# Last turn of a layer's attention: output transposes and projections moved to its second half, the MLP unit's transposes moved behind the third pair

### What does this kernel compute?

```python
def layer(x, c):
    sh1, sc1, g1, sh2, sc2, g2 = split(silu(c) @ W_ada + b_ada, 6)
    h = layernorm(x) * (1 + sc1) + sh1
    q, k, v = heads(h @ W_qkv + b_qkv)
    attn = softmax(q @ k.T * hd ** -0.5)
    x = x + g1 * ((attn @ v) @ W_proj + b_proj)
    h = layernorm(x) * (1 + sc2) + sh2
    return x + g2 * (gelu(h @ W_fc1 + b_fc1) @ W_fc2 + b_fc2)
```

### What does the change do?

On TensorE, the MLP unit's transposes move from behind the inexact scores of pair 4 to behind those of pair 5. The transposes of the previous batch's output and both of its projections leave the first half (and the fixed places in the second) and go between the pairs of a new function for the last turn's second half, and the two `fc1` pieces there move later. On ScalarE the last turn's modulations stand one pair later, the last of them behind the first half's output copy, and the copy of the transposed output stands behind the exponential of pair 4. On VectorE the two gated updates of x move into the second half, around the layer norm's statistics of the MLP's next units.

```diff
@@ scalar, first_half
                     for p in (1, 2, 3):
                         exponential(b, p)
-                        if b == B - 1:
-                            prepare(b, p - 1)
+                        if b == B - 1 and p > 1:
+                            prepare(b, p - 2)
+                    if b and b < B - 1:
+                        output_transposed(b - 1 + l * B)
+                    half_out(b, 0)
                     if b == B - 1:
-                        half_out(b, 0)
-                    if b:
-                        output_transposed(b - 1 + l * B)
-                    if b < B - 1:
-                        half_out(b, 0)
+                        prepare(b, KM)
@@ scalar, second_half
                     if inside:
                         exponential(b, 4)
+                        if not more:
+                            output_transposed(b - 1 + l * B)
@@ vector, second_half
                     if not more:
                         rests_of_h(units_m[l] + 1, 1, 0)
+                        update(b - 1, 0)
                         ln_stats(CT, CT)
                         ln_moments(CT)
+                        update(b - 1, 1)
                         ln_newton(CT)
...
-                    if b > 0:
+                    if b > 0 and more:
                         update(b - 1, 1)
@@ tensor, first_half
                     scores(b, 4)
-                    if last:
-                        pe.wait_ge(s["t_lo"], (l + 1) * B * 4)
-                        next_h(b)
                     if b:
                         output(before, 0)
                     values(b, 0)
                     pair_scores(b, 2)
                     scores(b, 5)
+                    if last:
+                        next_h(b)
                     if b:
                         output(before, 1)
                     pair_scores(b, 3)
                     scores(b, 6)
-                    if last:
-                        values(b, 1)
-                        scores(b, 7)
-                        pe.wait_ge(s["n_hi"], units_m[l] + CB)
+                    if b and not last:
+                        pe.wait_ge(s["t_lo"], (b + l * B) * 4 + 4)
                         output_transpose(before)
-                    else:
-                        if b:
-                            pe.wait_ge(s["t_lo"], (b + l * B) * 4 + 4)
-                            output_transpose(before)
-                        values(b, 1)
-                        scores(b, 7)
-                    if b:
+                    values(b, 1)
+                    scores(b, 7)
+                    if b and not last:
                         project(before, 0)
                     maxima(b, 1)
+
+                def last_half(b):
+
+                    pair_scores(b, 4)
+                    pe.wait_ge(s["n_hi"], units_m[l] + CB)
+                    output_transpose(b - 1 + l * B)
+                    pair_scores(b, 5)
+                    project(b - 1 + l * B, 0)
+                    pair_scores(b, 6)
+                    values(b, 2)
+                    fc1(FIRST[l], 0)
+                    pair_scores(b, 7)
+                    project(b - 1 + l * B, 1)
+                    fc1(FIRST[l], 1)
+                    values(b, 3)
@@ tensor, second_half
-                    elif not more:
-                        fc1(FIRST[l], 0)
                     if inside:
                         pair_scores(b, 5)
-                    if not more:
-                        project(b - 1 + l * B, 1)
-                        pair_scores(b, 6)
-                        values(b, 2)
-                        pair_scores(b, 7)
-                        fc1(FIRST[l], 1)
-                        values(b, 3)
-                        return
@@ tensor, the turns
                     first_half(b)
-                    second_half(b)
+                    if b < B - 1:
+                        second_half(b)
+                    else:
+                        last_half(b)
```

### What did one profiled run look like?

The page is one execution under the profiler, slowest core; times in us unless marked ns, Lnnn a source line. Parts: engine busy times, 40 slices in busy tenths (PEclk is TensorE's granted clock), DMA queues, the critical chain, the costliest instruction groups (busy, mean ns, idle before and its releaser), DMA issues.

```text
span 1858.1 us, 32750 instructions
## 1 busy us (share of the span) xinstructions
PE 1703.9 (92%) x13313; PEld 1404.8 (76%) x13313; DVE 1186.5 (64%) x3411; ACT 794.0 (43%) x1360; POOL 20.3 (1%) x37
## 2 busy tenths in 40 slices
PE   8768976999989998999989988999899999999998
PEld 4456855777768986777769876777678999999997
DVE  6788946677765656777756656777754644745434
ACT  2000014555544543555545444555553444544432
POOL 1300000000000000000000000000000000000000
PEclk9999998999989997999989988999999999999999
DMA  5122000000001100010010000100021211132100
GB/s 149 36 62 61 2 1 1 7 24 19 10 4 39 41 17 1 14 33 8 8 39 22 20 17 1 30 17 11 5 56 57 68 55 49 42 97 61 48 3 26
DMA packets 36119, 58.46 MB, mean 31 GB/s; under 512 B 4517, under 2 KB 30448, under 8 KB 35970
## 3 DMA queue, kind: packets, MB, share of 16 engines
q1 hardware_dynamic: 35970, 56.38, 10.8%
HBM read 53.78 MB, written 2.53 MB: 30 GB/s over the span
## 4 chain that ended last, share of the span: by engine, by line
PE 76%; DVE 15%; ACT 5%; issue 2%; DMA 1%; POOL 0%; DVEq 0%; SPq 0%; POOLq 0%; ACTq 0%
PE ps L1556 29%; PE ps L1742 18%; PE ps L1686 6%; PE ps L1614 4%; PE ps L1699 4%; ACT p_t L657 4%; DVE nmax L1126 4%; PE ps L1376 2%; PE ps L1659 2%; PE ps L1385 2%; PE ps L1670 1%; PE ps L1574 1%; PE ps L1370 1%; DVE k_lo L1120 1%; PE ps L1420 1%
## 5 line engine op out<-in xcount | busy, mean ns | idle before, releaser
L1233 DVE TENSOR_TENSOR mid_l<-mid,mid_h 128x512 fp32r<-128x512 f32 x216 | 148.9, 692 | 254.0 <-ACT mid L748 251.9
L1126 DVE TENSOR_REDUCE nmax<-ps 128x4 f32<-128x1024 f32 x192 | 234.9, 1224 | 86.2 <-PE ps L1659 85.1
L747 ACT ACTIVATE mid_h<-ps 128x512 fp32r<-128x512 f32 x216 | 129.7, 600 | 347.8 <-PE ps L1556 347.1
L657 ACT ACTIVATE p_t<-ps 128x1024 f32<-128x1024 f32 x192 | 196.9, 1026 | 165.5 <-PE ps L1686 165.5
L1742 PE MATMUL ps<-w_h,mid_h 128*128 128x288 f32 x864 | 256.7, 297 | 7.5 <-DVE mid_l L1233 5.0
L1742 PE MATMUL ps<-w_h,mid_l 128*128 128x288 f32 x864 | 255.7, 296 | 0.0
L1742 PE MATMUL ps<-w_l,mid_h 128*128 128x288 f32 x864 | 255.7, 296 | 0.0
L1742 PEld LDWEIGHTS ps<-w_h,mid_h 128*128 128x128 f32 x864 | 163.8, 190 | 18.2 <-DVE mid_l L1233 9.2
L1742 PEld LDWEIGHTS ps<-w_l,mid_h 128*128 128x128 f32 x864 | 163.6, 189 | 8.9
L1742 PEld LDWEIGHTS ps<-w_h,mid_l 128*128 128x128 f32 x864 | 163.1, 189 | 0.0
L1686 PE MATMUL ps<-q_r,k_r 32*128 32x256 f32 x768 | 129.6, 333 | 21.1 <-ACT p_t L657 17.8
(11 more groups left out here) (285 smaller groups left out, 3399.9 us busy)
## 6 DMA issues: line engine op xcount, KB each, us to landing
stage<-in_L_cond_w_dram SPq DMA_DIRECT2D x36, 576.0 KB
stage<-in_L_cond_w_dram SPq DMA_DIRECT2D x36, 144.0 KB
gate_a<-mods_scratch SPq DMA_DIRECT2D x24, 144.0 KB, 3.6
gate<-mods_scratch SPq DMA_DIRECT2D x24, 144.0 KB, 4.0
x_sb<-in_x_dram SPq DMA_DIRECT2D x1, 2304.0 KB, 23.5
stage<-in_L_cond_W_fc_dram SPq DMA_DIRECT2D x4, 576.0 KB
out_dram<-x_sb SPq DMA_DIRECT2D x4, 576.0 KB, 3.8
w_nat<-in_L_cond_W_dram SPq DMA_DIRECT2D x4, 567.0 KB
```

Source lines behind the costliest of these rows:

```text
L657: act.activation(p_t[:, n % PSLOTS, :, :, :], ps[:, EXACT:EXACT + 2, :].rearrange("p i (m t) -> p i m t", m=LT), ACT.Exp, scale=SCALE).the ...
L747: act.activation(mid_h[:, m % RING, :], ps[:, hidden_bank(n, m), :], ACT.Gelu_apprx_tanh)
L1126: V.tensor_reduce(nmax[:, :, 2 * p:2 * p + 2, ONE].rearrange("p l i -> p i l"), ps[:, MAXIMA:MAXIMA + 2, :].rearrange("p i (l t) -> p i l ...
L1233: V.tensor_tensor(mid_l[:, m % RING, :], mid32[:, m % RING, :], mid_h[:, m % RING, :], ALU.subtract).then_inc(s["m_lo"], 1)
```

### How long did it take before?

| what | value |
|---|---|
| median of three runs | 1868.08 us |
| profiled execution, own time | 1859.84 us |
| its span | 1858.1 us |
| TensorE matmuls (PE) busy | 1703.9 us, 92% |
| VectorE (DVE) busy | 1186.5 us, 64% |
| ScalarE (ACT) busy | 794.0 us, 43% |
| mean granted TensorE clock | 0.971 |
| one row maximum on VectorE (L1126) | 1224 ns, 192 times |
| one exponential on ScalarE (L657) | 1026 ns, 192 times |
| share of the chain that ended last | PE 76%, DVE 15%, ACT 5% |

### What was expected?

The prediction took TensorE (92% busy) to bound the kernel, losing its clock in a layer's last turn. A net 2.1 us a layer, 6 in all, plus 3 us of clock made 9 us: 1859 us, range 1847 to 1870 us.

### Did it help?

Change in run time: +0.41%.

The changed kernel took 1874.35 us (median of 20 runs, 1870.33 to 1879.98) beside 1868.07 us for the kernel before (20 runs, 1855.94 to 1879.87). The ratio is 1.0041, with a 95% interval of 1.0023 to 1.006: slower by 0.4%. The profiled execution took 1878.75 us, 4.4 us above the median of its kernel.

What follows compares the result with a forecast made beforehand.

Steps and rivals of the forecast that it cites:

- the clock falls still, later and in part: 3 us gained over the layers: Last turn of each layer: new idle ahead of pair 4 still lowers TensorE's clock, but less; 3 us gained in all.
- this way to a slower time: Rival: new idle ahead of pair 4 pulls the clock down in all three layers, 1875 us; no separate chance given.
- Its idle time: Just ahead of pair 4: removing filler exposes maximum, transposes and addition, about 2.5 us of idle TensorE.
- the third layer keeps its clock: Third layer's last turn: clock stays up longer before the change, its first projection taking 1.73 us against 3.25.
- First half: Last turn up to pair 4: 2.3 us less from second values to pair 4, 1 us less waiting for exponentials.
- The other 1 us: Ahead of the second values: ScalarE's earlier exponentials take away most of TensorE's 1.12 us wait, 1 us.
- Second half: Last turn from pair 4: output copy between exponentials and shorter cover pay back about 1.2 us a layer.
- Net: Last turn, both halves together without the clock: 2.1 us a layer gained, 6 us in all.

### Why was the prediction wrong?

The prediction was 1859 us, with a range of 1847 to 1870 us; the kernel took 1874.35 us, 0.4% more than the 1868.07 us before.

The main cause is TensorE's clock. The change takes an output transposition and a projection out of the stretch just ahead of the last turn's second half. What is left there is short work with two waits, 1.33 us for the last row maximum and 0.78 us for its addition to the queries. In the profiled execution the clock then stood at 1.2 GHz for 13.7 to 17.1 us in all three layers, over the densest work of the turn. From pair 4 to the MLP's first `fc2` the first layer took 24.4 us. With only these two waits filled by idle transposes the clock stayed at 2.4 GHz, that stretch took 18.6 us, and the kernel 1852.04 us, a ratio to the kernel before of 0.990 (0.988 to 0.993) in place of 1.004.

The times of whole executions say the same. Of 37 executions of the kernel before, timed beside the experiments, the eight fastest (1855.77 to 1861.52 us) had a mean granted clock of 0.971 to 0.973, and the others (1866.67 to 1878.36 us) one of 0.959 to 0.967. All 20 of the changed kernel had 0.958 to 0.965, so its quick executions are gone; the 30 with filled waits had 0.972 to 0.979.

**The step that failed: "the clock falls still, later and in part: 3 us gained over the layers".** It fell in full and in every layer. A turn is here the last turn of a layer, from the transposes of the row maxima ahead of it to the first `fc2`. With idle transposes holding the clock in both orders, it took 35.96 us before the change and 35.3, 35.2 and 35.7 us after; without them, it took 40.6 us on average before (nine turns of three profiles) and 41.5 us after (three turns of one). So the clock cost 4.6 us a turn before and 6.1 us after: over three layers 4.5 us lost, not 3 us gained. The 6.1 us come from one execution, 4.4 us slower than the median, and may be high for a usual one. The prediction named this way to a slower time and put it at 1875 us; what it misjudged is how likely it was. Its idle time was near (2.5 us forecast, with 0.6 us of TensorE's own transposes counted in; 2.1 us measured), but it took this idle as new. About as much had stood in the longer stretch before: 2.3 of 6.7 us in a layer that had only 3.4 us of low clock.

TensorE here stood idle for no longer than 1.33 us at a time, and yet dropped to the lower of its two levels. The Trainium skill, page "TensorE: Matmul & The Clock Gate", section "A second HAM failure mode: psum-queue depth-cycling", describes the like: short idle times between groups of matmuls, frequent enough, make the clock swing between its two levels. The trace agrees: in the first layer the fall followed waits of 1.11, 1.33 and 0.78 us, in the third layer it came already behind the first two, where the maxima's transposes took 1.12 us in place of 0.66.

**One execution was read as the rule.** The prediction took from the one profile that the third layer keeps its clock. Two more profiles of the same kernel had a low stretch of 17.1 and of 3.4 us in that turn. Of nine such turns before the change, four had 3.4 us of low clock and five had 13.7 to 27.3 us. The change did not add the fall to the third layer; in the profiles it made a frequent fall a constant one (six turns of six, three of them from a run in which one of VectorE's updates also stood later), and put it where the work is dense. That the thinned stretch made the fall more frequent is what fits; the runs show directly only that filling its waits stops it.

**First half: right in size, in part for another reason.** 3.3 us a layer were forecast; with the clock held in both orders, the turn's start to pair 4 went from 20.3 us to 16.6 us, 3.7 us less. From the second values to pair 4 it was 2.4 us, where 2.3 were forecast. The other 1 us was to come from the wait for exponentials ahead of the second values. It did not: that wait stayed at 1.11 us, since the exponential begins 0.2 us after its scores and lasts 1.02 us. By luck 1.25 us came off earlier in the turn: there a wait of 0.92 us ahead of the MLP unit's transposes and one of 0.53 us ahead of pair 3 went, and one of 0.24 us came.

**Second half: mis-sized.** 1.2 us a layer were to be paid back; it was 3.0 us at the full clock (15.6 to 18.6 us), and 3.4 us in the third layer. The forecast counted waits and forgot the moved work: the output transposes and one projection are 2.2 us of TensorE's busy time (13.80 to 16.00 us), and 0.8 us is idle, most of it ahead of the first `fc2`, whose wait grew from 1.66 to 2.29 us. Net 0.7, 0.7 and 0.3 us a layer in place of 2.1. The turns were forecast 9 us shorter and were 2.8 us longer; of these 11.8 us the clock makes 7.5 and the order 4.3.

**What the turns don't account for.** The changed kernel's profiled span is 1876.9 us, 9.9 us more than the mean of the three of before (1867.0 us). The three turns make 2.8 us of it. The stretch ahead of the first layer's last turn makes 2.7 us; the change does not touch it, and among the three profiles of before it differs by 5.6 us. The stretch from the third layer's first `fc2` to the end makes 4.2 us: it took 494.5 us, with 20.4 us of low clock (without the end of the span, where TensorE has no work), and 489.7 to 491.4 us with 10 to 14 us of low clock in the profiles of before. The changed order with filled waits took 492.8 and 491.2 us there, the old order with filled waits 488.3 us. Of the 20.4 us, 3.4 us are the third turn's low stretch running on. The rest are falls of another kind, for instance from 1650 to 1660 us in the changed kernel (us, busy by engine, PEclk, DMA share, GB/s):

```profile
1650.00:1660.00 10.00, 10.00 (x51) 9.23 (x50) 3.90 (x16) 2.24 (x4) 0.00 (x0) 0.66 0.21 61
```

TensorE shows no idle time in that window. What it ran there, from 1649.88 to 1653.75 us, are the matmuls of the experts' gate, with 4 columns each, where `fc1` has 512 and `fc2` 288. The clock falls among them, near 1652 us:

```profile
1651.36 0.36 PE L1559 MATMUL ps<-wg_h,h_h 128*128 128x4 f32 x2
...
1652.26 0.57 PE L1559 MATMUL ps<-wg_h,h_h 128*128 128x4 f32 x2
```

The gate runs four times in that stretch, in both kernels, and every other fall there comes during it or just behind it. So the gate's place is where this clock falls; that it is the cause, and whether the change makes these falls more frequent, was not tried.

### What carries over to other kernels?

Work that waits for nothing, standing between two dependent steps of another engine, also keeps TensorE busy, and with that it can bear on the clock of what follows: before moving it, look at how busy TensorE is left just ahead of the next dense stretch, and price that stretch at both clock levels. Compare two orders at one clock, for instance with idle transposes (their results are not used) in the waits: here that showed 0.3 to 0.7 us a layer between the orders, and 4.6 to 6.1 us a layer for the clock. Take several profiles before calling a clock level the habit of a stage.

### What did the runs show of the hardware?

Idle transposes, whose results nobody uses, made the kernel faster: 17 a layer took the changed kernel to 1852.04 us, 26 a layer the old one to 1854.87 us, against 1870.98 and 1870.72 us for the kernel before, timed beside them.

The same program had 30.8, 37.5 and 34.1 us of low clock in its three last turns together, and a mean granted clock of 0.971, 0.961 and 0.963 over the whole span, in executions of 1859.84, 1876.1 and 1870.44 us. So the clock differs from one execution to the next, and the time goes with it.

The clock also fell where TensorE shows no idle time at all (0.66 over 10 us in which it was busy all 10.00), during a run of matmuls with 4 columns each.
